# Reordered tile steps and first attention bodies in a fused feed-forward, attention, feed-forward kernel

## The edit

In the feed-forward steps of the second and third stage, `turn_h` comes behind the transposes of a later tile instead of in front of them. That step has no `ffn_down`; the next step has two, the first between the sixth and the seventh of its eight `ffn_up` products. VectorE and ScalarE follow that order, and some moments for the layer norm move by a step. In the first bodies, the values of the first slot come in three parts around the fills `pf1` and `q2`; the first two scores of the third slot stand between the transposes of the second; the fills `m0` to `m3` come earlier; and the third slot's probabilities are transposed in front of the fourth slot's scores, with its values earlier too. The operations are the same in kind and number but for the splitting of the values' loop. ScalarE's list and the rest of VectorE's follow in the same order and are left out here.

```diff
             return (p * NG + g) * 4 + k
@@ -343,7 +343,7 @@
             "third":  ["q1", None, "q3", None],
         }] * (NPAIR - 1)
 
-        FIRST = [["pf1", "q2", "m0", "m1", "pe0", "q3", "m2", "m3", "w0", "q0", "w1"]] \
+        FIRST = [["pf1", "q2", "m0", "m1", "m2", "pe0", "m3", "q3", "w0", "q0", "w1"]] \
             + [["pf1", "q2", "pe0", "q3", "q0"]] * (NPAIR - 1)
 
...
@@ -759,26 +759,31 @@
                     turn_x(u + 1, u)
                     ffn_down(f - 4)
                     return
-                if s and i >= 5 and i % HT == 1:
-                    if i == 5:
-
-                        pe.wait_ge(y_added, all_y(s - 1))
-                    ffn_up(f, u)
-                    turn_h(f // HT - 1)
+                if s and i >= 6 and i % HT == 2:
+
+                    ffn_up(f, u, 0, 6)
+                    ffn_down(f - 6)
+                    ffn_up(f, u, 6, KD)
                 else:
                     ffn_up(f, u)
                 if i + 2 < NF[s]:
                     turn_ffn(s, i + 2)
+                if i >= 5 and i % HT == 1:
+                    if s and i == 5:
+
+                        pe.wait_ge(y_added, all_y(s - 1))
+                    turn_h(f // HT - 1)
                 if i == 5:
-                    if s == 0:
-                        turn_h(0)
                     pe.wait_ge(bm_hi, s + 1)
                     pe.wait_ge(bm_lo, s + 1)
+                    return
+                if s == 0:
+                    if i == 6:
+                        ffn_down(f - 6)
+                elif i % HT != 1:
+                    ffn_down(f - 5)
                 if i == NF[s] - 1 and LAT[s]:
                     turn_x(u + 1, u)
-                lag = 5 if s else 6
-                if i >= lag:
-                    ffn_down(f - lag)
                 if i == NF[s] - 1:
                     ffn_down(f - 4)
...
@@ -869,49 +874,52 @@
                 score(1, 2)
                 turn_latents(n)
                 score(1, 3)
-                values(slot_n(p, 0, 0), 0, True)
+                values(slot_n(p, 0, 0), 0, True, 0, 1)
                 pe.wait_ge(lat_hi, 4 * (n + 1))
                 pe.wait_ge(lat_lo, 4 * (n + 1))
                 fills("pf1")
+                values(slot_n(p, 0, 0), 0, True, 1, 2)
                 fills("q2")
+                values(slot_n(p, 0, 0), 0, True, 2, NS)
                 turn(1, 0)
                 turn(1, 1)
+                score(2, 0)
                 turn(1, 2)
+                score(2, 1)
                 turn(1, 3)
-                score(2, 0)
-                score(2, 1)
+                fills("m0")
                 values(slot_n(p, 0, 1), 1, False)
                 if p == 0:
-                    fills("m0")
+                    fills("m1")
                     score(2, 2)
-                    fills("m1")
+                    fills("m2")
                     score(2, 3)
                     fills("pe0")
                     outputs(0)
-                    fills("q3")
-                    outputs(1)
-                    fills("m2")
+                    fills("m3")
                 else:
                     fills("pe0")
                     score(2, 2)
-                    fills("q3")
                     outputs(0)
                     score(2, 3)
+                    fills("q3")
                     outputs(1)
+                turn(2, 0)
+                turn(2, 1)
+                outputs(*([1] if p == 0 else [2]))
+                turn(2, 2)
+                turn(2, 3)
+                if p == 0:
+                    fills("q3")
+                    outputs(2)
                 score(3, 0)
                 score(3, 1)
-                fills("m3")
-                turn(2, 0)
-                turn(2, 1)
-                outputs(2)
+                fills("w0")
+                values(slot_n(p, 0, 2), 2, False)
                 score(3, 2)
-                turn(2, 2)
-                fills("w0")
+                score(3, 3)
+                fills("q0")
                 outputs(3)
-                score(3, 3)
-                turn(2, 3)
-                fills("q0")
-                values(slot_n(p, 0, 2), 2, False)
                 fills("w1")
...
-            def values(n, k, first):
+            def values(n, k, first, j0=0, j1=NS):
 
                 b = k // 2
-                pe.wait_ge(pt_hi, 4 * n + 4)
-                pe.wait_ge(pt_lo, 4 * n + 4)
-                if not first:
-                    pe.wait_ge(o_hi, n)
-                    pe.wait_ge(o_lo, n)
-                for j in range(NS):
+                if j0 == 0:
+                    pe.wait_ge(pt_hi, 4 * n + 4)
+                    pe.wait_ge(pt_lo, 4 * n + 4)
+                    if not first:
+                        pe.wait_ge(o_hi, n)
+                        pe.wait_ge(o_lo, n)
+                for j in range(j0, j1):
                     t = b * NS + j
                     s = slice(j * P, SEQ)
                     last = products(bank_pv[:, s], three(lat[:, 0, t, :], lat[:, 1, t, :], pT[:, 0, j, s], pT[:, 1, j, s]),
                                     start=(j == 0), stop=(j == NS - 1))
-                last.then_inc(pv_done, 1)
+                if j1 == NS:
+                    last.then_inc(pv_done, 1)
...
@@ -1668,8 +1676,11 @@
             def ffn_step(s, i):
                 c = (F0[s] + i) // HT
                 last = i == NF[s] - 1
-                if s and i >= 5 and i % HT == 1:
+                turning = i >= 5 and i % HT == 1
+                if turning:
                     turned_h(c - 1)
+                    if i + 2 < NF[s]:
+                        turned_x(U0[s] + i + 2)
                 for n in mom_at(s, i, True):
                     mom_ffn(s, n)
                 if i >= HT and i % HT == 0:
@@ -1677,26 +1688,22 @@
                     gates(c - 1, 2)
                 if s == 0 and i == 2:
                     dve.wait_ge(gate_in, 32)
-                if s == 0 and last:
+                if i >= 6 and i % HT == 2 or s == 0 and last:
                     ffn_add(s, i - 6)
-                    mom_lat(s, 1)
+                    for j in first_lats(s, i):
+                        mom_lat(s, j)
                 if i % HT == 3:
                     gates(c, 0)
-                if i + 2 < NF[s]:
+                if i + 2 < NF[s] and not turning:
                     turned_x(U0[s] + i + 2)
-                if s == 0 and i == 5:
-                    turned_h(0)
-                if s == 0:
-                    if i >= 6:
-                        ffn_add(s, i - (5 if last else 6))
-                elif i >= 5 and not (s == 2 and last):
+                if i >= 6 and not turning and not (s == 2 and last) and not (s == 0 and i == 6):
                     ffn_add(s, i - 5)
+                if s == 1 and i == NF[1] - 2:
+                    mom_lat(s, 1)
                 if LAT[s] and last:
                     turned_x(U0[s] + NF[s])
-                if not (s == 0 and last):
-                    for j in first_lats(s, i):
-                        mom_lat(s, j)
-                if LAT[s] and last:
+                    if s == 1:
+                        mom_lat(s, 2)
                     ffn_add(s, i - 4)
                     if s == 0:
                         mom_lat(s, 2)
...
@@ -1771,49 +1778,50 @@
                 latents(n)
                 maxi(1, 2)
                 maxi(1, 3)
+                norms(p, 0, 1)
+                fills("q2")
                 o_split(slot_n(p, 0, 0), 0)
-                norms(p, 0, 1)
-                split_wpe(p, 1)
-                fills("q2")
                 turn(1, 0)
                 turn(1, 1)
+                maxi(2, 0)
                 turn(1, 2)
+                maxi(2, 1)
                 turn(1, 3)
-                maxi(2, 0)
-                maxi(2, 1)
+                split_wpe(p, 1)
+                fills("m0")
                 o_split(slot_n(p, 0, 1), 1)
                 if p == 0:
-                    fills("m0")
+                    fills("m1")
                     maxi(2, 2)
-                    fills("m1")
+                    fills("m2")
                     maxi(2, 3)
                     norms(p, 0, 2)
                     adds(0)
-                    fills("q3")
-                    adds(1)
...
```

More of the change, by code:

```diff
@@ L324, in first_lats @@
                 return []
-            return [{6: [0], 7: [1]}, {13: [0], 14: [1], 15: [2]}][s].get(i, [])
+            return [{6: [0], 7: [1]}, {14: [0]}][s].get(i, [])
         def slot_n(p, g, k):
@@ L1247, in ffn_step @@
                 c = (F0[s] + i) // HT
-                if s and i >= 5 and i % HT == 1:
-                    turned_h(c - 1)
+                if s == 1 and i == NF[s] - 1:
+                    norm_lat(s, 0)
                 keep_h(F0[s] + i)
@@ L1252, in ffn_step @@
                     turned_ffn(s, i + 2)
-                if s == 0 and i == 5:
-                    turned_h(0)
-                if s == 0 and i == NF[0] - 1:
+                if i >= 5 and i % HT == 1:
```

(55 more changed lines are left out.)

## What the kernel has to compute

```python
def ffn(x, router_w, router_b, A, Bm):
    probs = softmax(x @ router_w.T + router_b)
    topv, topi = top_k(probs, 2)
    w = scatter(topi, topv / sum(topv))            # (tokens, 8)
    h = einsum('nd,erd->ner', x, A) * w[:, :, None]
    return einsum('ner,eor->no', h, Bm) * (8.0 / 16)

def attn(x, wq_a, q_norm_w, wq_b, wkv_a, kv_norm_w, wkv_b, wo):
    q = rms_norm(x @ wq_a.T, q_norm_w) @ wq_b.T    # 32 heads, 128 + 64 rotary
    kv_c, k_pe = split(x @ wkv_a.T)                # 128 latents, 64 rotary
    k_nope, v = split(rms_norm(kv_c, kv_norm_w) @ wkv_b.T)
    scores = (q_nope @ k_nope.T + rope(q_pe) @ rope(k_pe).T) * scale
    return softmax(causal(scores)) @ v @ wo.T

x = x + 0.5 * ffn(layernorm(x))
x = x + attn(layernorm(x))
x = x + 0.5 * ffn(layernorm(x))
```

## Baseline

| | |
|---|---|
| median of 3 runs | 2345.43 us (2345.33 to 2346.41) |
| profiled execution, its own time | 2345.35 us |
| its span | 2343.5 us |
| granted TensorE clock, mean | 0.998 |
| TensorE matmuls busy | 2298.7 us (98%) |
| VectorE busy | 1627.9 us (69%) |
| ScalarE busy | 950.6 us (41%) |
| GpSimd busy | 522.0 us (22%) |
| share of the chain that ended last | TensorE 93%, VectorE 4%, ScalarE 1%, GpSimd 1%, issue 1% |

### Profiler output for the unedited kernel

How to read it: one execution, slowest core, us unless ns; L and a number is a source line. 1 busy time by engine, 2 the same in 40 slices (tenths; PEclk the granted TensorE clock), 3 DMA queues, 4 the chain that set the end, 5 groups by cost and what they waited for, 6 DMA issues and landing times.

```text
span 2343.5 us, 40833 instructions
## 1 busy us (share of the span) xinstructions
PE 2298.7 (98%) x12828; PEld 1975.3 (84%) x12828; DVE 1627.9 (69%) x3581; ACT 950.6 (41%) x2313; POOL 522.0 (22%) x578
## 2 busy tenths in 40 slices
PE   8989999999999999999999999999999999999999
PEld 7968888888888888888788878888888888888888
DVE  7656766666766767666787667666666666666776
ACT  5544443434434334334454433333333333333333
POOL 4321112221122211122033322222222222222211
PEclk9999999999999999999999999999999999999999
DMA  4023333333322233333231222222222222222221
GB/s 165 5 76 108 105 107 109 109 100 109 93 77 92 84 101 105 108 109 97 97 113 43 77 48 80 79 78 77 76 78 79 79 79 79 79 79 79 76 64 72
DMA packets 102076, 203.47 MB, mean 87 GB/s; under 512 B 12800, under 2 KB 42496, under 8 KB 99968
## 3 DMA queue, kind: packets, MB, share of 16 engines
q1 hardware_dynamic: 80512, 156.55, 22.3%
q10 hardware_dynamic: 21504, 46.14, 6.1%
HBM read 97.78 MB, written 54.53 MB: 65 GB/s over the span
## 4 chain that ended last, share of the span: by engine, by line
PE 93%; DVE 4%; ACT 1%; issue 1%; POOL 1%; DMA 0%; SPq 0%; DVEq 0%; POOLq 0%; ACTq 0%
PE ps L669 78%; PE ps L996 6%; PE ps L737 4%; PE ps L953 2%; PE ps L683 1%; DVE arena L1531 1%; PE ps L959 1%; ACT arena L1157 1%; DVE stats L1540 1%; DVE xacc L1632 1%; DMA xacc<-in_x 0%; ACT stage L1157 0%; PE ps L1126 0%; PE ps L749 0%; DMA stage<-stage 0%
## 5 line engine op out<-in xcount | busy, mean ns | idle before, releaser
L669 PE MATMUL ps<-arena 128*128 128x512 f32 (+1 forms) x4032 | 963.8, 380 | 8.9 <-DVE arena L1531 4.2
L1531 DVE TENSOR_TENSOR arena<-ps,arena 128x384 fp32r<-128x384 f32 (+4 forms) x920 | 548.6, 601 | 478.0 <-ACT arena L1157 471.9
L1157 ACT ACTIVATE arena<-ps 128x384 fp32r<-128x384 f32 (+4 forms) x920 | 469.8, 527 | 850.2 <-PE ps L669 447.5
L669 PEld LDWEIGHTS ps<-arena 128*128 128x128 f32 x4032 | 674.3, 190 | 128.9 <-issue 13.0
L669 PE MATMUL ps<-zT,arena 128*128 128x512 f32 (+1 forms) x1746 | 446.5, 400 | 1.2 <-ACT stage L1157 0.7
L1423 ACT ACTIVATE stage<-ps,negmax 128x128 f32<-128x128 f32 (+3 forms) x512 | 270.8, 529 | 352.0 <-DVE negmax L1841 348.0
L1862 DVE TENSOR_TENSOR xacc<-ps,xacc 128x512 f32<-128x512 f32 x512 | 351.6, 687 | 75.7 <-PE ps L669 67.3
L669 PEld LDWEIGHTS ps<-zT,arena 128*128 128x128 f32 x1746 | 317.0, 188 | 69.9 <-ACT stage L1157 1.0
L2069 POOL TENSOR_TENSOR stage<-stage,pos_tab 128x512 f32<-128x512 f32 (+2 forms) x66 | 83.0, 1257 | 1297.7 <-ACT stage L1157 1290.6
L669 PE MATMUL ps<-keyT,arena 128*128 128x128 f32 (+3 forms) x1536 | 347.7, 334 | 2.8 <-ACT stage L1423 2.5
L669 PEld LDWEIGHTS ps<-keyT,arena 128*128 128x128 f32 x1536 | 258.1, 189 | 58.9 <-issue 16.2
(11 more groups left out here) (86 smaller groups left out, 1298.0 us busy)
## 6 DMA issues: line engine op xcount, KB each, us to landing
kept_out<-arena SPq DMA_DIRECT2D x16, 2048.0 KB, 6.3
arena<-kept_out ACTq DMA_DIRECT2D x32, 1024.0 KB, 5.7
arena<-arena SPq DMA_DIRECT2D x248, 128.0 KB, 2.3
stage<-in_wo SPq DMA_DIRECT2D x16, 1024.0 KB, 6.1
stage<-stage SPq DMA_DIRECT2D x248, 64.0 KB, 2.0
kept_q<-arena SPq DMA_DIRECT2D x16, 768.0 KB, 7.6
arena<-kept_q ACTq DMA_DIRECT2D x32, 384.0 KB, 3.1
out<-xacc SPq DMA_DIRECT2D x15, 512.0 KB, 2.7
```

What stands on the lines that cost most here:

```text
L669: last = nc.tensor.matmul(dst, w, m, start=start and n == 0, stop=stop and n == len(passes) - 1, skip_group_check=skip)
L1157: return nc.scalar.activation(dst, src, ACT.Copy)
L1531: return nc.vector.tensor_tensor(dst, src, part.bitcast(F32), ALU.subtract)
```

## A guess before measuring

TensorE, with matmuls filling 98% of the span, was taken to bound the kernel, so only idle gaps could be won. 4.2 us in the first bodies plus 2.0 in the middle feed-forward stage gave 2345.4 to 2339.2 us, between 2335.5 and 2344.5.

## On the chip

Run time stayed within half a per cent, down by 0.14%.

The changed kernel takes 2341.46 us (median of 20 runs, 2339.91 to 2344.53) against 2345.01 us (20 runs, 2342.87 to 2348.31). The ratio is 0.9986 (95% interval 0.9979 to 0.9992), so about 3.3 us or 0.14% are won, between 1.9 and 4.9 us; the medians are 3.55 us apart. The profiled execution took 2343.0 us, 1.5 us more than the median.

What follows compares the result with a forecast made beforehand.

Steps and rivals of the forecast that it cites:

- the case called likeliest: Whole kernel: faster by more than 0.2%, chance 0.65, against 0.26 for within 0.2% and 0.09 for slower.
- 4.2 us for the bodies: First bodies of both pairs: five TensorE gaps of 6.6 us together are addressed, of which 4.2 us are won.
- 2.0 us for the steps: Middle feed-forward stage: TensorE's waits for gated tiles and their low part, at most 5.6 us, are covered; 2.0 us won.
- nothing in the last stage: Last feed-forward stage: only one place with such waits, so no gain is expected.
- the prediction's warning: Middle feed-forward stage: VectorE is busy 62.05 of 74 us, and two down-products in one step must wait for each other's addition.
- The strongest way to the other side: Reordered VectorE delays TensorE at doubled down-products and new transposes by about 3 us more than the gaps that go: 2348.5 us.

## Looking back

### Why the prediction was right in the whole and wrong in its parts

The forecast was 2339.2 us, 6.2 us faster, between 2335.5 and 2344.5 us; measured were 2341.46 us, about 3.3 us faster. Direction and range held, but the case called likeliest, faster by over 0.2%, did not: it is 0.14%, between 0.08 and 0.21%. By the medians of kernels with parts of the change, the drain's line won 4.3 us, the first bodies 2.3 us, and the steps lost 3.0 us, 3.6 us in all, against 4.2 us for the bodies and 2.0 us for the steps in the forecast. That the time still fell into the range is luck: 4.3 us of gain that were not counted stood against 5.0 us too much for the steps and 1.9 us too much for the bodies.

**The main cause of the gain was overlooked.** The change moves one line on VectorE in the drain, the stretch behind each attention in which the last slot is finished while the next feed-forward stage begins: the low part of the last slot's values (`o_split`) now goes in front of the low part of the router weights (`split_ra`). The diff printed above leaves this line out. This line alone, put into the kernel before, took the median from 2345.08 to 2340.80 us; it shortened the first drain from 31.02 to 28.51 us and the second drain with the last stage from 71.15 to 68.93 us. Before, VectorE idled 3.32 us for the router weights' high part with the values queued behind it, ready for the last 2.49 us of that in the first drain, and TensorE waited 2.83 us, once in each drain; the granted clock read half for 3.4 us at each of these gaps. With the line moved both are gone, and TensorE waits about 1.5 us for an addition instead. VectorE did not take the ready operation past the waiting one. The Trainium skill ("TensorE: Matmul & The Clock Gate", the row on engine queues in the table at its head) calls the queues of VectorE and ScalarE strictly first in, first out. The traces agree with it by that 3.32 us of idle time. The prediction counted nothing in the last stage, which was right of its reordered steps alone; the 2.2 us won there are the drain's.

**The reordered steps of the long feed-forward stage.** The prediction read 5.6 us of waits there (for gated tiles and for their low part) and counted 2.0 us of gain. These waits went, 5.6 us became 0.3 us, but the step failed that their time would be won: the waits of the whole steps added up to 7.3 us before and 8.1 us after. With the steps put back and all else of the change left in, the kernel took 2338.49 us, 2.97 us less than the changed kernel. In the changed kernel's profile these steps take 83.35 us instead of 78.05 us; 4.45 us of that is longer busy time of the same products, so this execution, with 10.2 us at half the clock in the steps, shows more than the usual loss.

The moments of the next tile (they feed its layer norm) now stood behind two low parts instead of one, and the first of the two waits for ScalarE; TensorE then waited twice about 3 us for the normalised tile, and the clock fell there. With the moments moved in front of both, the kernel took 2339.42 us, these waits fell from 5.8 to 1.3 us, the clock did not fall there, and the steps took 78.85 us. So their place is the cause of 2.0 of the 2.97 us.

That the steps are still no shorter than unchanged was in the prediction's warning: two second products in one step wait for each other's addition (such waits rose from 0.7 to 3.4 us with the moments in front, and the waits of the steps added up to 7.2 us), and VectorE, busy 62.05 of 74 us before, has little room. This warning should have set the sum, not only trimmed it.

**The first bodies.** The prediction counted 4.2 of 6.6 us of gaps. The kernel with the drain's line and the new bodies is 2.31 us faster than the one with the drain's line alone (2338.49 against 2340.80 us), and in the profiles this lies in the first pair, whose body went from 42.16 to 39.83 us in every kernel with the new order. 2.95 us of gaps had been addressed there, so a share of three quarters was the right size. In the second pair, where 3.65 us were addressed, the old gaps went, too, but others of 3.86 us took their place: the values' wait for the turned probabilities (1.47 us), the third slot's transposes (1.04 us), a score between the second slot's transposes (0.47 us), and, ahead of the reordered part, the first score of the body (0.88 us). Latents and body of that pair took 123.86 and 123.39 us in the two profiles with the old body (the kernel before, and the one with the drain's line alone) and 123.64 to 124.49 us in the three with the new one, so no gain can be shown there. The wait of the first score is 0.88 to 1.02 us in all three with the new body and missing in both with the old. It seems to go back to a DMA that swaps halves for the rotary positions: GpSimd waits longer for it, and the score's operand follows later. GpSimd's wait before and after, and then the score after:

```profile
1314.72 1.47 POOL L2074 TENSOR_TENSOR stage<-stage,pos_tab 128x512 f32<-128x512 f32 x1 [1.15 <-DMA stage<-stage]
```

```profile
1315.99 1.29 POOL L2082 TENSOR_TENSOR stage<-stage,pos_tab 128x512 f32<-128x512 f32 x1 [2.33 <-DMA stage<-stage]
...
1326.11 0.53 PE L669 MATMUL ps<-keyT,arena 128*128 128x128 f32 x3 [0.88 <-DVE arena L1539]
```

The view names VectorE for the score, but that operation ended 0.87 us before the score began; that the moved data was last to come is read from the times and was not tested. Why the DMA landed later is open.

**The strongest way to the other side** was named as a delay by VectorE, about 3 us more than the gaps that go, at the doubled products and the new transposes. A loss of that size came, 2.97 us in the steps; 2.0 us of it came from the place of the moments, and the drain outweighed it.

### What to carry to other kernels

Read a diff to its last line: here one swapped pair on an engine that was thought secondary was worth more than the large reordering, since an operation that is ready must not stand behind one that waits for another engine. When a wait is hidden by a reorder, follow what the same engine issues next, and for whom; the operation put later may begin the longest chain of the step. Add up all waits of a stage before counting the ones that an order removes: here they stayed between 7.2 and 8.1 us in the three orders tried, on a stage whose second engine was busy for 84%.

### What the runs showed of the hardware

In the profiles of the two kernels, before and after, TensorE's clock read 0.50 (1.2 of 2.4 GHz) at gaps of 2.83, 2.74 and 3.10 us. But a long gap is not all there is to it. With the drain's line alone moved the clock fell as well, in the steps and in the latents of the second pair. Busy time by engine of these two stretches (the seventh number is the clock):

```profile
1213.60:1217.00 3.40, 3.19 (x14) 2.72 (x15) 3.40 (x5) 1.51 (x3) 0.00 (x0) 0.51 0.27 107
1336.50:1339.90 3.40, 3.40 (x14) 3.30 (x15) 2.74 (x10) 1.31 (x6) 0.72 (x1) 0.50 1.01 345
```

The gaps beside them were 0.88 and 1.31 us; the kernel before has gaps of 0.89 and 1.31 us at the same places and no fall there. The first fall cost nothing: those steps took 78.09 us, against 78.12 us in the changed kernel with the steps put back and no fall, since TensorE then waited 2.1 us for low parts instead of 3.5. In the changed kernel with the moments put first, gaps of up to 1.9 us in the long stage brought no fall. Nor was it the same in all executions of one kernel: of the changed kernel's 20, the five with a mean clock of 1.000 took 2339.9 to 2340.9 us, and the two with 0.997 took 2343.3 and 2343.4 us; the slowest, 2344.5 us, had 0.998. What decides whether the clock falls stays open. The median of the five, 2340.5 us, is still 2.0 us above the median with the steps put back (2338.49 us), so the falls are only a part of what the steps cost.
